# Row normalisation of an expert-routing head: from ScalarE alone to ScalarE and VectorE

## The edit

Of each group's four row tiles ScalarE now normalises the first two. VectorE normalises the other two with one `tensor_scalar` each. In VectorE's program `rows(0)` stands ahead of the loop over the groups, and `rows(g + 1)` stands ahead of `route(g)`. A semaphore of its own (`normed_v`) counts VectorE's groups; TensorE's `turn` and GpSimd's scatter wait for both.

```diff
@@ gpsimd
             pl.wait_ge(normed, NG)
+            pl.wait_ge(normed_v, NG)
@@ vector
             dve.wait_ge(padded, 1)
+
+            def rows(g):
+                dve.wait_ge(rs_ready, chunk_of(g) + 1)
+                for b in range(GB * g + GB // 2, GB * g + GB):
+                    last = v.tensor_scalar(hn[:, b, :], m.x[:, b, :], rs[:, b:b + 1], shift[:, b:b + 1], ALU.mult, ALU.add)
+                last.then_inc(normed_v, 1)
+
+            rows(0)
             for g in range(NG):
+                if g + 1 < NG:
+                    rows(g + 1)
                 route(g)
                 if g >= 1:
                     chance(g - 1)
@@ scalar
                     act.wait_ge(rs_ready, chunk_of(g) + 1)
-                    for b in range(GB * g, GB * g + GB):
+                    for b in range(GB * g, GB * g + GB // 2):
                         last = f_.activation(hn[:, b, :], m.x[:, b, :], ACT.Identity, scale=rs[:, b:b + 1], bias=shift[:, b:b + 1])
                     last.then_inc(normed, 1)
@@ tensor, turn(u)
                 if shared(u):
                     pe.wait_ge(normed, u + 1)
+                    pe.wait_ge(normed_v, u + 1)
```

More of the change, by code:

```diff
@@ L1230, in s @@
         return sem(n + name)
-    measured, pooled, moment, rs_ready, normed = s("measured"), s("pooled"), s("moment"), s("rs_ready"), s("normed")
+    measured, pooled, moment, rs_ready, normed, normed_v = (
+        s("measured"), s("pooled"), s("moment"), s("rs_ready"), s("normed"), s("normed_by_vector"))
     own_weights, turned, kept, routed, exped, onehot, prob_ready = (
```

## The program it belongs to

```python
mu = jnp.mean(x, axis=-1, keepdims=True)
var = jnp.mean(jnp.square(x - mu), axis=-1, keepdims=True)
h = (x - mu) / jnp.sqrt(var + LN_EPS) * ln_gamma + ln_beta
shared_out = jax.nn.silu(jnp.einsum('btd,fd->btf', h, sw1)) @ sw2.T
probs = jax.nn.softmax(h @ router_w.T, axis=-1)
top_prob = jnp.max(probs, axis=-1)
top_idx = jnp.argmax(probs, axis=-1)
h1 = jax.nn.silu(jnp.einsum('btd,efd->ebtf', h, ew1))
eo = jnp.einsum('ebtf,edf->ebtd', h1, ew2)
gate = jax.nn.one_hot(top_idx, N_EXPERTS, dtype=h.dtype) * top_prob[..., None]
routed_out = jnp.einsum('ebtd,bte->btd', eo, gate)
return shared_out + routed_out
```

## Baseline

| | |
|---|---|
| time, median of 3 runs | 683.36 us (681.05 to 683.41) |
| profiled execution: its own time, its span | 682.03 us, 680.3 us |
| TensorE busy | 547.7 us (81%) |
| VectorE busy | 431.3 us (63%) |
| ScalarE busy | 402.2 us (59%) |
| GpSimd busy | 319.6 us (47%) |
| normalisation on ScalarE (L1544) | 32 instructions, median 478 ns, the first at 209.7 us, the last at 231.3 us |
| granted TensorE clock, 222.0 to 236.2 us | 0.50 |

### Its profile

One profiled execution on the slowest core, in us unless ns is written; L12 is line 12 of the kernel. 1 busy time (PEld: TensorE's weight loads), 2 busy tenths in 40 slices (PEclk: granted clock), 3 DMA queues, 4 the chain that ended last, 5 costly groups with the idle time before them and its releaser, 6 DMA issues.

```text
span 680.3 us, 15475 instructions
## 1 busy us (share of the span) xinstructions
PE 547.7 (81%) x5518; PEld 350.6 (52%) x5518; DVE 431.3 (63%) x1221; ACT 402.2 (59%) x857; POOL 319.6 (47%) x406
## 2 busy tenths in 40 slices
PE   4659899999977969376722679999998788999996
PEld 1334455556546924145611357777777554444443
DVE  5546777766634555158833767778778755767764
ACT  2116667667868715167762147667676655777776
POOL 7122211269989157546735867765401211443321
PEclk9678999999996579778756789999999999999998
DMA  2879633422000001241224544554541000000011
GB/s 71 150 99 265 120 72 61 51 33 38 3 2 1 0 32 54 86 108 48 64 62 78 83 70 64 70 68 62 65 57 13 2 2 0 17 16 17 16 32 32
DMA packets 47867, 37.13 MB, mean 55 GB/s; under 512 B 7088, under 2 KB 45232, under 8 KB 47792
## 3 DMA queue, kind: packets, MB, share of 16 engines
q1 hardware_dynamic: 43120, 31.54, 25.7%
q0 software_dynamic: 2048, 4.20, 2.5%
q10 hardware_dynamic: 2624, 0.41, 0.5%
HBM read 13.32 MB, written 9.44 MB: 33 GB/s over the span
## 4 chain that ended last, share of the span: by engine, by line
PE 32%; POOL 11%; DVE 9%; issue 7%; DMA 5%; ACT 5%; DVEq 0%; POOLq 0%; ACTq 0%
PE bank L1178 13%; POOL h_sorted L1351 4%; PE bank L847 3%; PE bank L823 3%; DVE a_nmax L647 3%; DMA a_back<-y_sorted,pos 3%; PE bank L806 2%; DVE e_th L1468 2%; POOL a_back L481 2%; DMA qs<-a_nmax_t 1%; PE bank L1687 1%; PE bank L1179 1%; PE bank L1188 1%; PE bank L1203 1%; POOL e_first L1325 1%
## 5 line engine op out<-in xcount | busy, mean ns | idle before, releaser
L647 DVE TENSOR_REDUCE a_nmax<-bank 128x4 f32<-128x384 f32 (+1 forms) x256 | 151.5, 617 | 73.1 <-PE bank L803 43.8
L536 ACT ACTIVATE a_prob<-bank 128x512 f32<-128x512 f32 x256 | 148.1, 599 | 64.2 <-PE bank L819 36.0
L1178 PE MATMUL bank<-qs 128*128 128x512 f32 x192 | 89.4, 601 | 4.1 <-ACT qs L1155 4.1
L847 PE MATMUL bank<-a_prob,a_vs 128*32 128x128 f32 (+1 forms) x1536 | 68.9, 312 | 3.1 <-ACT a_o_t L536 3.1
L297 POOL TENSOR_TENSOR a_wide<-a_mv,eps 128x4 f32<-128x4 f32 x16 | 3.2, 200 | 134.2 <-DVE a_mv L289 134.1
L806 PE MATMUL bank<-a_ks,qs 127*128 127x128 f16 x512 | 47.2, 226 | 16.7 <-DVE a_nmax L647 16.6
L847 PEld LDWEIGHTS bank<-a_prob,a_vs 128*32 128x32 f32 x1536 | 40.0, 109 | 25.9 <-issue 17.1
L1178 PEld LDWEIGHTS bank<-qs 128*128 128x128 f32 x192 | 34.0, 190 | 36.2 <-issue 30.6
L1018 POOL TENSOR_SCALAR a_ks<-a_ks 128x512 f32<-128x512 f32 x32 | 19.7, 616 | 66.4 <-ACT a_ks L1132 65.8
L803 PE MATMUL bank<-a_ks,qs 127*64 127x96 f16 x1024 | 39.2, 221 | 13.8 <-DVE a_nmax L647 6.7
L806 PEld LDWEIGHTS bank<-a_ks,qs 127*128 127x128 f16 x512 | 32.8, 100 | 27.8 <-DVE a_nmax L647 25.7
(11 more groups left out here) (229 smaller groups left out, 1258.3 us busy)
## 6 DMA issues: line engine op xcount, KB each, us to landing
qs<-a_hi SPq DMA_DIRECT2D x28, 128.0 KB
qs<-a_lo SPq DMA_DIRECT2D x28, 128.0 KB
h_sorted<-a_empty SPq DMA_DIRECT2D x5, 512.0 KB, 9.7
e_h_in<-h_sorted SPq DMA_DIRECT2D x10, 256.0 KB, 5.2
y_sorted<-e_y SPq DMA_DIRECT2D x10, 256.0 KB, 2.3
x_res<-in_x SPq DMA_DIRECT2D x8, 256.0 KB, 6.3
a_ctx_tok<-in_ctx SPq DMA_DIRECT2D x8, 256.0 KB, 8.8
a_ks<-a_hi SPq DMA_DIRECT2D x16, 128.0 KB
```

The costliest lines, as they stand in the source:

```text
L536: return f.activation(out, in_, func, **more)
L647: v.tensor_reduce(nmax[t % 2][:, 4 * u:4 * u + 4], src, AX.X, ALU.max, negate=True).then_inc(maxed, 1)
L847: last = mm.matmul(weighted_out[VM * u:VM * u + VM, S * i:S * i + WIDE], values[:, pv % GB, h if layer == 1 else c, :], probs[:, h:h + WID ...
L1178: mm.matmul(tile, self.xp[g % 2][:, t % GB, tap:tap + S], self.taps[:, tap, :], start=tap == 0, stop=False)
```

## On the chip

New time over old: 1.0169, so slower.

The changed kernel takes 693.91 us (median of 4 runs, 691.9 to 695.85) beside 682.44 us of the kernel before (4 runs, 681.05 to 683.41): a ratio of 1.0169, 95% interval 1.0133 to 1.0206, 11.5 us slower. The profiled execution of after took 695.85 us with a span of 694.1 us; that is the longest of its four, so its excess over the profiled one of before, 13.8 us, is larger than that of the medians.

A forecast was written before the change was run, and what follows sets the result against it. TensorE was taken to bound the routing head; six steps of 28.5 us against 15.4 add 13.1, less 0.8 at the start, about 12.3 on 683.4, giving 695.7 us. Expected: 695.5 us, range 692.5 to 698.5.

The forecast's parts named there:

- VectorE's program order: Routing head: tiles of g+1 stand behind routing of g-1, so each turn from the third waits; 4.80 us instead of 2.57.
- TensorE bounds the head: Routing head, about 216 to 236 us: TensorE runs nearly without a gap, six steps of 2.57 us, 216.47 to 231.88.
- The gain at the start: Start of the routing head: ScalarE relieved of two 0.48 us tiles per group, worth at most 0.8 us once.
- The step, turn to turn: Routing head: turn and logits, hand-over, routing and chance, two tiles, hand-over back make 4.80 us instead of 2.57.
- Turn and logits: Term of the routing head's step: TensorE's turn of a group and its logits take 2.62 us.
- the hand-over to VectorE: Term of the routing head's step: passing from TensorE's logits to VectorE's routing, 0.04 us by estimate.
- The two tiles: Term of the routing head's step: VectorE's two normalisation tiles take 0.68 us, at 341 ns for such a tile.
- The tiles started 1.31 us after the routing did: Term of the routing head's step: routing and chance on VectorE, ahead of the tiles, take 1.41 us.
- The hand-over back: Term of the routing head's step: passing from VectorE's tiles to TensorE's next turn, 0.05 us by estimate.
- the sum: Routing head: six steps take 28.8, less 0.3 as the first has no chance: 28.5 us against 15.4, 13.1 more.
- No slack behind the head: From the head to the 32 scatters and beyond: no slack absorbs the delay; what follows starts about 12.3 us later.
- The other side: Routing head: VectorE's part done while TensorE works, last turn some 0.5 us earlier, kernel 682.9 us; within 0.5% given 0.05.

The follow-up runs named there:

- the kernel without the relay: The change with VectorE's tiles issued one group earlier (two groups ahead): 684.75 us beside 682.37 of before, ratio 1.0041; again 684.27 beside 682.38, ratio 1.0023.

## Review

### Why the prediction was right

The forecast was 695.5 us (692.5 to 698.5) and slower; measured were 693.91 us against 682.44, 11.5 us more where about 12.3 had been summed.

**The main cause is VectorE's program order.** VectorE's two tiles of group g+1 stand behind the routing of group g-1, which waits for the logits of g-1, and TensorE issues the turn of g+1 right behind those logits. So TensorE stands idle 1.7 to 2.2 us ahead of each turn from the third on. With the same tiles issued one group earlier (from here on, the reordered kernel) this idle time was gone but for one wait of 0.92 us for GpSimd's last factors, the last turns lay 2.45 us apart instead of 4.62, the first scatter came at 243.07 us instead of 254.76, and the kernel took 684.75 us beside 682.37: some 9 of the 11.5 us are gone by the order alone. With all tiles left on ScalarE and only the wait for that routing and the chance behind it added to each turn, the kernel took 692.09 us, 9.7 more than before. The Trainium skill's page "PSUM — Partial Sum Buffer", section "Engine vs sequencer instructions", states that VectorE's queue is a strict first-in, first-out one; the trace agrees, as the tiles' inputs had been ready since 222.72 us (the last factors), yet the tiles of group 6 started at 237.99, right behind the chance.

**TensorE bounds the head, nearly without a gap: right in the main.** Six steps took 15.41 us before, and 15.51 us in the reordered kernel, where half of each group's tiles are off ScalarE. So the relief of ScalarE did not shorten them. But the mean of 2.57 us per step hides a second limit, GpSimd's factors. Before, five steps took 2.39 to 2.53 us, and the one that ends in the first turn of groups 4 to 7 took 3.08, 0.45 of them idle, since the last factors were ready only at 222.73 us. In the reordered kernel that step took 3.52 us. There the relief did count: from the factors to this turn it took 1.13 us instead of 1.74, and the first scatter followed the last factors by 19.96 us instead of 20.63.

**The gain at the start, at most 0.8 us for two tiles less on ScalarE: right.** The turn behind the second chunk of factors (groups 1 to 3) came at 215.69 instead of 216.47, 0.78 earlier.

**The step, turn to turn, 4.80 us forecast, 4.62 measured: the term that was mis-sized.** Turn and logits took 2.59 (2.62 forecast) and the hand-over to VectorE 0.05 (0.04). The two tiles took 0.57 us and not twice 0.34: the second starts before the first has ended, which a median for one instruction does not show. The tiles started 1.31 us after the routing did, not 1.41, as they also overlapped the last instruction of the chance. The hand-over back took 0.10, not 0.05. Over six steps the sum was 28.5 and the trace has 27.59 (215.69 to 243.28). Most of the rest of the distance between 695.5 and 693.91 lies in the starting point: the sum began at 683.4 us, the median of three executions, and with the fourth the median is 682.44.

**No slack behind the head: right.** The last turn was 11.40 us later and the first scatter was 11.40 us later; the median of the kernel followed with 11.5. In the profiled executions the stretch from there to the last stage took 303.0 us, before 300.6, but two executions of the reordered kernel differ by more in it (299.5 and 302.9). With each of VectorE's tiles computed twice the scatter came another 4.67 us later than in the change, 1.4 of it from ahead of the head, and the kernel took 701.13 us.

**The other side, that VectorE's part fits under TensorE's and the kernel takes 682.9 us,** is what the reordered kernel does in the head, where the first scatter came 0.3 and 0.7 us earlier than before in two profiles. Its time did not follow: 684.75 beside 682.37 us, and 684.27 beside 682.38 in a second set (ratios 1.0041, interval 1.0017 to 1.0065, and 1.0023, interval 0.999 to 1.0055). The second interval contains a ratio of 1, so no excess is shown there. In both profiles the head is early, so an excess, where there is one, does not arise in it; its cause is not settled.

**How the profile names the cause.** Ahead of the late turns its page puts the idle time down to ScalarE's tiles. Their start and end (237.26 to 238.12, turn at 238.66) and the program order show that they belong to the next turn; VectorE's ended at 238.56. A counter that two engines' programs reach at different times has to be read with both programs in hand.

### What to carry to other kernels

Before work moves to an engine with free time, write down that engine's instruction list and ask, for each new instruction, which wait stands ahead of it. If that wait is for a result of the engine that is to be fed, the two take turns instead of overlapping, and the price is the whole round trip per step, here 2.0 us of idle time for 0.57 us of work. One more group of distance removed it. And work taken off an engine that does not bound the stage brings only what it saves where the bounding engine waits for it, at the turns that need fresh factors: 0.78 us at the first such turn here, and some 0.6 us at the last one in the kernel without the relay.

### What the runs showed of the hardware

Neighbouring tiles of 128x128 f32 on VectorE overlap: each shows 341 ns (median), yet a pair takes 0.57 us, and in a row of four the starts lie about 0.26 us apart.

In the kernel with VectorE's tiles one group earlier, a VectorE tile that ran beside a GpSimd multiplication of 0.72 us took 735 ns instead of 341, and TensorE's turn at 224.24 us followed 0.10 us behind the pair (both views of that kernel: the timeline, then the instructions of the tile's line at 222 to 225 us, in ns, shortest, median and longest):

```profile
223.07 0.72 POOL L1345 TENSOR_TENSOR e_w_own<-e_w_own,s_rows 128x256 f32<-128x256 f32 x1
...
223.15 0.99 DVE L1485 TENSOR_SCALAR e_h_in<-x_res,e_rs,e_shift 128x128 f32<-128x128 f32 x2 [0.84 <-POOL e_shift L1340]
```

```profile
L1485 DVE TENSOR_SCALAR e_h_in<-x_res,e_rs,e_shift x2: 334/534/735, 223.1 to 223.8; 128x128 f32<-128x128 f32 x2
```

The Trainium skill's page "SBUF — State Buffer", section "Who interferes with whom", says that a VectorE instruction in a mode with two ports and a GpSimd instruction exclude each other for the whole of an instruction. The 735 ns fit that, if these tiles run in such a mode, which no run here shows; but the trace agrees only in part. In the changed kernel, beside GpSimd's power of 2.90 us, the same pair of tiles lost nearly nothing, 0.60 instead of 0.57 us:

```profile
218.87 2.90 POOL L1334 TENSOR_TENSOR e_again<-e_again,minus_half 128x16 f32<-128x16 f32 x1
...
219.35 0.60 DVE L1485 TENSOR_SCALAR e_h_in<-x_res,e_rs,e_shift 128x128 f32<-128x128 f32 x2
```

So the measurement decides: a GpSimd instruction's length alone does not tell what VectorE loses beside it. No run here isolates why the two differ.
